# A three-block transformer kernel on one core: plain gate products, an earlier addition and reordered products in its last stage, and two earlier loads before its fifth stage

**Profiler page.** How to read it: one execution, slowest core, us unless ns; L and a number is a source line. 1 busy time by engine, 2 the same in 40 slices (tenths; PEclk the granted TensorE clock), 3 DMA queues, 4 the chain that set the end, 5 groups by cost and what they waited for, 6 DMA issues and landing times. The chain is left out here.

```text
span 3175.9 us, 93258 instructions
## 1 busy us (share of the span) xinstructions
PE 3072.8 (97%) x36544; PEld 2419.5 (76%) x36544; DVE 1840.6 (58%) x3427; ACT 1500.3 (47%) x3683; POOL 578.0 (18%) x1413
## 2 busy tenths in 40 slices
PE   8999999999999999999999999899999999899986
PEld 6888887767777777777777888677888887788875
DVE  5656668478888888888875544413333333454442
ACT  4555555377777777777773222213333333122110
POOL 0000001055555545555540000000000002100000
PEclk9999999999999999999999999999999999999998
DMA  5333333566666666766666433222333336543201
GB/s 201 100 107 94 112 93 100 165 205 218 213 208 210 213 210 211 217 213 209 212 205 195 119 112 113 76 97 88 99 114 98 98 98 213 149 120 108 77 7 46
DMA packets 505145, 456.03 MB, mean 144 GB/s; under 512 B 34049, under 2 KB 468737, under 8 KB 499842
## 3 DMA queue, kind: packets, MB, share of 16 engines
q1 hardware_dynamic: 471490, 362.87, 37.3%
q0 software_dynamic: 33344, 88.46, 8.7%
HBM read 321.10 MB, written 130.02 MB: 142 GB/s over the span
## 5 line engine op out<-in xcount | busy, mean ns | idle before, releaser
L816 PEld LDWEIGHTS ps_o<-weights_t,v_all 32*128 32x128 f32 x17408 | 509.1, 186 | 107.1 <-issue 107.1
L816 PE MATMUL ps_o<-weights_t,v_all 32*128 32x128 f32 x17408 | 557.8, 276 | 2.7 <-ACT o_t L716 1.8
L800 PE MATMUL ps_scores<-k_slot,q_slot 128*32 128x288 f32 (+1 forms) x8192 | 525.9, 396 | 7.1 <-PEq L97 4.7
L705 ACT ACTIVATE probs<-masked,shift 128x544 f32<-128x544 f32 x512 | 382.9, 748 | 244.3 <-DVE shift L751 242.1
L751 DVE CUSTOM_DVE_ANT_0 masked<-ps_scores,reach,scale_now 128x544 f32<-128x544 f32 x512 | 390.1, 762 | 168.1 <-PE ps_scores L800 165.0
L800 PEld LDWEIGHTS ps_scores<-k_slot,q_slot 128*32 128x32 f32 x8192 | 241.4, 110 | 200.9 <-issue 8.9
L764 DVE STREAM_TRANSPOSE weights_t<-probs 128x544 f32<-128x544 f32 x512 | 377.0, 737 | 23.5 <-ACT probs L710 10.5
L710 ACT ACTIVATE probs<-probs,inv 128x544 f32<-128x544 f32 x512 | 375.8, 734 | 0.0
L84 POOL COPY k_slot<-k_pool 128x256 f32 x1024 | 358.2, 409 | 36.0 <-issue 35.4
L906 ACT ACTIVATE s_h_hi<-s_h_raw 128x2048 fp32r<-128x2048 f32 x64 | 122.8, 1919 | 508.9 <-PE s_ps L60 489.6
L58 PE MATMUL ps_proj<-w_hi,x_hi 128*128 128x512 f32 x768 | 310.0, 404 | 22.9 <-DVE w_lo L390 12.9
(11 more groups left out here) (181 smaller groups left out, 4602.1 us busy)
## 6 DMA issues: line engine op xcount, KB each, us to landing
v_all<-vpool_in SPq DMA_DIRECT2D x1024, 128.0 KB, 3.0
qT_scratch<-turned SPq DMA_DIRECT2D x64, 512.0 KB, 3.2
q_slot<-qT_scratch POOLq DMA_DIRECT2D x64, 512.0 KB, 3.5
oT_scratch<-o_t POOLq DMA_DIRECT2D x128, 256.0 KB, 5.1
s_h_raw<-oT_scratch SPq DMA_DIRECT2D x32, 1024.0 KB, 5.7
aT_scratch<-s_o_t SPq DMA_DIRECT2D x32, 1024.0 KB, 5.6
s_h_raw<-aT_scratch SPq DMA_DIRECT2D x32, 1024.0 KB, 5.8
w_raw<-w_in SPq DMA_DIRECT2D x12, 1024.0 KB, 6.1
```

The lines of the kernel that those rows point to most:

```text
L705: act.activation(probs[:, k % BUF, :], masked[:, k % 2, :], ACT.Exp, bias=shift[:, k % BUF:k % BUF + 1], scale=-1.0, accum_out=total[:, k ...
L800: m = pe.matmul(ps_scores[q * S:(q + 1) * S, k % 2, cols], q_slots[j][:, head, r * S:(r + 1) * S], k_slots[j][:, pages, head * PSIZE:(head ...
L816: m = pe.matmul(ps_o[:, q, 0:GS], v_all[rows, j, t, e * D:(e + 1) * D], weights_t[rows, g, :, t * S:(t + 1) * S], start=t == 0, stop=t == NPP)
```

**Old kernel.**

| | us |
|---|---|
| median of three runs | 3175.51 |
| the profiled execution | 3177.39 |
| its span, from the first to the last instruction | 3175.9 |
| TensorE busy in the span | 3072.8 |
| VectorE, ScalarE, GpSimd busy | 1840.6, 1500.3, 578.0 |
| mean granted clock of TensorE | 0.985 of full speed |

**Task.**

```python
x = x + attn(cond(x, Wq, Wk, Wv, Wo, ..., k_cache, v_cache, block_table, lens), w_qkv, w_dense)
x = x + ffn(cond2(x, subjects, weights), W_base, b_base, W_gate, A, B)

def cond2(x, subjects, weights):            # a 32x32 matrix per sequence mixes its 32 tokens
    return einsum('bct,bcd->bdt', x, weights[subjects])

def ffn(x, W_base, b_base, W_gate, A, B):   # E = 8 experts of rank R = 16, two per token
    result = einsum('bnd,od->bno', x, W_base) + b_base
    probs = softmax(einsum('bnd,ed->bne', x, W_gate))
    top_p, top_i = top_k(probs, 2);  top_p = top_p / sum(top_p)
    route_w = sum(one_hot(top_i, E) * top_p[..., None], axis=-2)
    hw = einsum('bnd,erd->bner', x, A) * route_w[..., None]
    return result + einsum('bner,eor->bno', hw, B) * SCALING
```

**Modification.** In stage 6 the mixed tile is also copied as it is (`y_plain`, by ScalarE, ahead of the high part), the gate product takes that copy and the unsplit weights in four float32 matmuls instead of twelve, and the low part is subtracted from the copy in SBUF instead of from PSUM. The splits of the gate weights go. In the second part VectorE adds a tile's result first and then makes the low part and the bias of the tile after next; TensorE runs `base(t + 3)` after the low-rank product of tile `t` and `turn(t + 2)`, and three instead of four base products stand ahead of the first two transposes. In the seam, the high part of unit 0 moves one unit earlier on ScalarE, SP loads the heads of unit 3 right behind those of unit 2, ahead of the last store, and the four small tensors are loaded after the first eight units of stage 5.

```diff
@@ over_heads, sync
         load_w(sp, 1, 1)
-        if loads:
-            loads(sp)
...
-                if not (last and k >= UN - 2) and not (seam and first and k == 0):
+                if not (last and k >= UN - 2) and not (seam and first and k < 2):
                     sp.wait_ge(h_lo_done, i * UN + k + 1)
                     load_h(sp, i * 2 + (k + 2) // NT, (k + 2) % NT, k % 2)
         groups(0, True, False)
+        if loads:
+            loads(sp)
@@ stage4, sync
                     if last and k == UN - 1:
                         sp.wait_ge(heads["h_lo_done"], 1)
                         heads["load_h"](sp, 0, 2, 0)
+                        sp.wait_ge(heads["h_lo_done"], 2)
+                        heads["load_h"](sp, 0, 3, 1)
                     sp.wait_ge(o_free, n + 2)
@@ stage4, scalar
-                    if last and k >= UN - 2:
-                        heads["h_high"](act, 0, k - (UN - 2))
+                    if last and k in (UN - 3, UN - 1):
+                        heads["h_high"](act, 0, int(k == UN - 1))
@@ stage6, scalar
                 act.wait_ge(y_done, t + 1)
+                act.activation(y_plain[:, t, :], ps_y[:, t % 4, :], ACT.Copy).then_inc(y_copied, 1)
                 act.activation(y_high[:, t, :], ps_y[:, t % 4, :], ACT.Copy).then_inc(y_hi_done, 1)
@@ stage6, vector
                 dve.wait_ge(y_hi_done, t + 1)
-                dve.tensor_tensor(y_low[:, t, :], ps_y[:, t % 4, :], y_high[:, t, :].bitcast(F32), ALU.subtract).then_inc(y_lo_done, 1)
+                dve.wait_ge(y_copied, t + 1)
+                dve.tensor_tensor(y_low[:, t, :], y_plain[:, t, :], y_high[:, t, :].bitcast(F32), ALU.subtract).then_inc(y_lo_done, 1)
...
             for t in range(TILES):
-                if t + 2 < TILES:
-                    low_of(t + 2)
-                    bias_of(t + 2)
...
                 dve.tensor_tensor(done[:, t % 2, :], x2[:, t, :], ps_y[:, t % 4, :], ALU.add).then_inc(added, 1)
+                if t + 2 < TILES:
+                    low_of(t + 2)
+                    bias_of(t + 2)
@@ stage6, tensor
-                pe.wait_ge(y_lo_done, t + 1)
+                pe.wait_ge(y_copied, t + 1)
                 if t >= 2:
                     pe.wait_ge(g_copied, t - 1)
                 for k in range(KC):
-                    m = split_product(pe, ps_g[:, t % 2, 0:E + ER], y_high[:, t, cols], y_low[:, t, cols],
-                                      wga[1][:, k, :], wga[2][:, k, :], k == 0, k == KC - 1)
+                    m = pe.matmul(ps_g[:, t % 2, 0:E + ER], y_plain[:, t, k * P:(k + 1) * P], wga[:, k, :], start=(k == 0), stop=(k == KC - 1))
...
                 if t >= 4:
-                    pe.wait_ge(y_lo_done, t - 3)
+                    pe.wait_ge(y_hi_done, t - 3)
...
-            for t in range(4):
+            pe.wait_ge(y_lo_done, TILES)
+            for t in range(3):
                 base(t)
             for t in range(2):
                 turn(t)
+            base(3)
             for t in range(TILES):
-                if 1 <= t and t + 3 < TILES:
-                    base(t + 3)
                 pe.wait_ge(hw_lo_done, t + 1)
                 split_product(pe, ps_y[:, t % 4, :], hw_hi[:, t % 2, :], hw_lo[:, t % 2, :], lb[1][:, :], lb[2][:, :],
                               False, True).then_inc(out_done, 1)
                 if t + 2 < TILES:
                     turn(t + 2)
+                if 1 <= t and t + 3 < TILES:
+                    base(t + 3)
```

More of the change, by code:

```diff
@@ L1333, in stage6 @@
         loaded, mix_done, order_set, split_done = f["loaded"], f["mix_done"], f["order_set"], f["split_done"]
-        y_high, y_low = mixed
-        gate_h = hold(nc.sbuf_tensor("s6_gate_h", [P, TILES, E + ER], F32))
+        y_plain, y_high, y_low = mixed
+        gate_h = f["gate_h"]
         pick = [hold(nc.sbuf_tensor(f"s6_pick{k}", [P, TILES, E], F32)) for k in range(4)]
@@ L1347, in stage6 @@
         y_done = hold(nc.semaphore("s6_y_done"))
+        y_copied = hold(nc.semaphore("s6_y_copied"))
         y_hi_done = hold(nc.semaphore("s6_y_hi_done"))
@@ L1468, in _ @@
             pe.wait_ge(mix_done, 1)
-            pe.wait_ge(split_done, 3)
+            pe.wait_ge(split_done, 2)
+            pe.wait_ge(loaded, 64)
             def gate(t):
-                pe.wait_ge(y_lo_done, t + 1)
+                pe.wait_ge(y_copied, t + 1)
                 if t >= 2:
@@ L1475, in gate @@
                 for k in range(KC):
-                    cols = slice(k * P, (k + 1) * P)
-                    m = split_product(pe, ps_g[:, t % 2, 0:E + ER], y_high[:, t, cols], y_low[:, t, cols],
-                                      wga[1][:, k, :], wga[2][:, k, :], k == 0, k == KC - 1)
+                    m = pe.matmul(ps_g[:, t % 2, 0:E + ER], y_plain[:, t, k * P:(k + 1) * P], wga[:, k, :], start=(k == 0), stop=(k == KC - 1))
                 m.then_inc(g_done, 1)
@@ L1594, in build @@
                      lb=[place(nc.sbuf_tensor(f"s6_lb{k}", [P, HID], F32R if k else F32)) for k in range(3)],
-                     wga=[place(nc.sbuf_tensor(f"s6_wga{k}", [P, KC, E + ER], F32R if k else F32)) for k in range(3)],
+                     wga=place(nc.sbuf_tensor("s6_wga", [P, KC, E + ER], F32)),
+                     gate_h=place(nc.sbuf_tensor("s6_gate_h", [P, TILES, E + ER], F32)),
                      bias=place(nc.sbuf_tensor("s6_bias", [P, HID], F32)),
@@ L1603, in build @@
             mixed = [place(nc.sbuf_tensor(f"s6_y_{part}", [P, TILES, HID], F32R)) for part in ("hi", "lo")]
+            place(nc.sbuf_tensor("under_y_plain", [P, 4352], F32))
+            mixed.insert(0, place(nc.sbuf_tensor("s6_y_plain", [P, TILES, HID], F32)))
         hold(nc.sbuf_tensor("lower", [P, 2 * KC * TOK], F32))
@@ L1654, in loads @@
         def loads(sp):
-            sp.dma_start(f["wga"][0][:, :, :].rearrange("p k n -> p (k n)"), a["wga"]).then_inc(f["loaded"], 16)
+            sp.dma_start(f["wga"][:, :, :].rearrange("p k n -> p (k n)"), a["wga"]).then_inc(f["loaded"], 16)
             sp.dma_start(f["wb"][0][:, :, :].rearrange("p k n -> p (k n)"), a["wb"]).then_inc(f["loaded"], 16)
@@ L1682, in high_parts @@
             act.activation(f["wb"][1][:, :, :], f["wb"][0][:, :, :], ACT.Copy).then_inc(f["high_done"], 1)
-            act.activation(f["wga"][1][:, :, :], f["wga"][0][:, :, :], ACT.Copy).then_inc(f["high_done"], 1)
             act.activation(f["lb"][1][:, :], f["lb"][0][:, :], ACT.Copy).then_inc(f["high_done"], 1)
         def low_parts(dve):
-            dve.wait_ge(f["high_done"], 3)
-            for raw, high, low in (f["wb"], f["wga"]):
-                dve.tensor_tensor(low[:, :, :], raw[:, :, :], high[:, :, :].bitcast(F32), ALU.subtract).then_inc(f["split_done"], 1)
+            dve.wait_ge(f["high_done"], 2)
+            raw, high, low = f["wb"]
+            dve.tensor_tensor(low[:, :, :], raw[:, :, :], high[:, :, :].bitcast(F32), ALU.subtract).then_inc(f["split_done"], 1)
             raw, high, low = f["lb"]
```

**After the run.** The edit saved 1.8% of the run time.

The changed kernel takes 3120.67 us (median of four runs, 3116.58 to 3121.3) beside 3176.82 us for the kernel before on the same chip (3174.41 to 3179.27): a ratio of 0.9821, with a 95% interval of 0.9804 to 0.9838. In a second comparison five runs of it gave 3117.48 and nine of before 3179.06 us: 0.9807 (0.9794 to 0.982). The forecast was 3116 us, the range 3108 to 3127. The profiled execution of after took 3116.58 us with a span of 3115.0, so it is 60.9 us shorter in span than before's.

What follows compares the result with a forecast made beforehand. TensorE is busy almost throughout, so time comes only from its waits, lower clock or less work. Gains of 49.5 us in stage 6 and 10 in the seam, 59.5 in all, took the median from 3175.51 to 3116 us; range 3108 to 3127.

Steps and rivals of the forecast that it cites:

- The loop: Stage 6, eleven base-product periods: nothing waits, full clock, period 3.75 us instead of 6.93; gain 35.0 us.
- the second: Rival, stage 6 loop: base products go on waiting for something else, period stays 6.93 us; 3151 us, chance 0.04.
- the fourth rival: Stage 6: the lower clock all through makes the kernel slower, adding 87 us; 3203 us, chance 0.02.
- The gates: Stage 6, first part: four float32 gate matmuls instead of twelve, 0.47 us less a tile; gain 7.0 us.
- The last gate's wait: Stage 6, last gate: waits for gate 13's copy, 2.2 us of work against TensorE's 1.8, leaving 7.0 of 7.5 us.
- The third rival: Stage 6 gates: float32 passes as dear as split matmuls, 7.4 us lost instead of 7.0 gained; 3130 us, chance 0.03.
- The start of the second part: Stage 6, gates' end to first base product needing an addition: 13.3 us instead of 16.4; gain 3.1 us.
- The tail: Stage 6, last base product's start to the end: 9.6 us instead of 14.0; gain 4.4 us.
- The seam: Start of the down projection: 2.7 us wait goes, some 2.2 of 8.6 us stay; gain 10 us (5 to 14.7).
- the first rival: Seam: the wait only changes its name, no gain there; 3126 us, chance 0.08.
- the step with which that paragraph begins: Seam: unit 0's earlier high part removes the 2.7 us wait and lower clock; units 0 and 1 run 4.4 us earlier.
- The small loads: Stage 5: four small tensors, 1.8 MB, moved later, costed at nothing; up to 6 us once if cover were missing.

Runs made afterwards that it cites:

- e1: Changed kernel with only VectorE's order undone (low part and bias of tile t + 2 again ahead of tile t's addition): 3121.78 us.
- e3: Changed kernel with both VectorE's and TensorE's loop orders undone, three base products ahead of the first transposes kept: 3159.46 us.
- e2: Changed kernel with only TensorE's loop order undone (next base product again ahead of the low-rank product): 3131.53 us.
- e7: Changed kernel with the gates as before (twelve split matmuls, split gate weights, no plain copy): 3124.98 us.
- e9: Changed kernel with the seam's loads as before, only unit 0's early high part kept: 3122.75 us in one run.
- e10: Changed kernel with unit 0's high part as late as before, the seam's changed loads kept: 3115.25 us in one run.
- e12: Changed kernel with the four small loads ahead of the first group again, early high part and early unit 3 heads kept: 3124.92 us in one run.
- e11: Changed kernel with unit 3's heads requested as late as before, early high part and later small loads kept: 3124.91 us in one run.
- e5: The changed kernel run once more, with nothing changed: 3117.48 us.

**Why the prediction was right, point by point.**

*The loop.* The mechanism held, and both parts of the price with it: the waits and the lower clock behind them. Forecast 35.0 us, measured 36.9; the period was taken at 3.75 us and is 3.58. Two sizes were off. The transpose got 0.25 us, but the next matmul starts 0.03 us behind it (3072.62 and 3072.65 above), and the whole tile is only 0.15 us longer than the 3.43 given to its fifteen matmuls. And 3.75 leans towards the 3.82 of a tile with a restart, which the new order doesn't have. The prediction named VectorE's queue first as the cause and didn't divide the gain between the two orders; alone, TensorE's brings 36.2 us (e1 against e3) and VectorE's 25.4 (e2 against e3). With no wait for `added` and the clock at 1.00, the second and the fourth rival fell.

*The gates.* Forecast 7.0 (3.4 to 7.5), measured 6.1 by e7. A tile fell by 0.41 us rather than 0.47: the gate takes 0.93 us for the 0.91 estimated, and the mix 0.89 for 0.86, so that the two last 1.82 us and not 1.77. The last gate's wait is 0.35 us, for the copy of an earlier one, as the working said. The third rival fell, and the group above shows why: a plain gate matmul is two records (128 for 64), not four, and a record costs 0.93 / 8 = 0.116 us, the price of one split matmul (1.38 / 12 = 0.115). Eight records stand against twelve. The Trainium skill's four passes ("FP8 and Floating Point Precision", "TensorE Precision Notes") don't show in the trace as four records; I had priced each pass as one split matmul, and that was the rival's error.

*The start of the second part.* Forecast 13.3 us and a gain of 3.1; measured 13.06 and 3.5 (from 16.53). TensorE and VectorE do meet: with VectorE's old order (e1) it is 14.14. With both orders back (e3) it is 14.11, so the other 2.4 us come from the part of the change that e3 keeps, three base products instead of four ahead of the first transposes.

*The tail.* Forecast 9.6 us and a gain of 4.4; measured 10.13 and 3.9. The chain is the one that was forecast, with the last addition waiting 0.76 us for a store's buffer; the last base product and the product of tile 13 take 4.16 us up to the addition instead of 3.64. With four buffers it is 9.51. What the forecast didn't see is why before's tail was so long: its last base product ran at the lower clock, behind the last of the waits (window, columns as in the earlier trace rows):

```profile
3161.88:3165.50 3.62, 3.62 (x9) 2.90 (x10) 0.00 (x0) 0.00 (x0) 0.00 (x0) 0.55 0.19 72
```

In e3, with the same orders, the last tile had 1.00, and the tail took 12.33 us. So 1.7 of the 3.9 us hang on which tiles got the lower clock, and the orders bring 2.2: VectorE's 0.9 (e1) and TensorE's 1.3 (e2).

*The seam.* Forecast 10 us (5 to 14.7), measured 10.8. Brought to the same start (1.8 us earlier), the weights' load went out at 2691.1 (forecast: the store lands at 2690.4), ScalarE had them at 2696.0 (2695.3), and unit 3 started at 2702.1 (2701.4); the wait left there was 2.15 us (2.2). So the chain was right link by link, and the first rival fell. Unit 3 starts 8.8 us earlier after the last scores (39.46 us instead of 48.29); the other 2.0 us of the 10.8 are the lower clock behind the old wait (0.50 from 2711 to 2715 us in before, 1.00 behind the wait of 2.15), of which the forecast had given 0.8 and at most 1.7. Also right, but worth nothing by itself, is the step with which that paragraph begins: the wait ahead of unit 0 went and unit 1 starts 4.4 us earlier (13.39 us after the last scores instead of 17.75), but e9 and e10 show that the 4.4 us given for it are not a gain of their own, since unit 3's head sets when the down projection goes on. The small loads were costed at nothing in their new place, and no wait appears behind them there. The forecast gave them no part in the gain either: it is under 1 us beside the early request (e12), and 5.7 without it (e11).

*The sum.* 59.5 forecast; 62.7 by stretches, of which some 1.6 are the clock at the start of stage 6 and 1.7 that of before's last tile. The terms were off by 0.4 to 1.9 us and not all to one side (loop, start and seam too low, gates and tail too high), so some of it cancels: 1.7 us are left of 4.5. The medians fell by 56.2 us in the first comparison and 61.6 in the second; the runs of one kernel differ by 5 to 10 us, as where the profiled run of e5 came to stage 4's last scores at 2670.45 us and that of after at 2664.47.

**What to carry to other kernels.**

When an engine waits for an answer from another, look first for work of its own that can stand between the question and the answer: reordering the waiting engine freed the whole loop here (76.3 to 39.4 us), reordering the answering one only part of it (50.2). Price such a wait with its restart and with the lower clock behind it, which together were three quarters as much as the wait (16.1 us against 20.8). At a seam follow the chain behind the last wait to its first link, the transfer that is requested late or lies behind others, and try the edits one at a time: an earlier start of the consumer is worth nothing while that chain sets the end, and two edits that shorten the same chain don't add.

**What the runs showed of the hardware that was not expected.**

**The clock after a wait.** The prediction expected about half of the lower clock to stay in the seam. After waits of 1.66 and 2.15 us (after) and of 1.83 and 2.42 us (e5) the windows behind them are at 1.00. Two windows behind the wait of 2.75 us in e10 and one around the 10.22 us in e9, columns as in the earlier trace rows:

```profile
2667.00:2669.00 2.00, 1.98 (x7) 1.58 (x8) 1.92 (x3) 0.00 (x0) 0.00 (x0) 0.73 1.03 354
2669.00:2671.00 2.00, 2.00 (x6) 1.60 (x5) 1.28 (x2) 1.25 (x2) 0.00 (x0) 0.50 0.96 348
```

```profile
2705.00:2715.00 10.00, 7.59 (x22) 6.00 (x23) 9.09 (x7) 1.94 (x2) 0.17 (x1) 0.59 0.40 110
```

Yet in the loop of before and of e3 waits of only 1.89 us, one in every tile, are followed by the lower clock in seven of ten and in eight of eleven tiles, and waits of 0.73 us in every tile (e2) by none. The length of one wait alone doesn't decide it, and no run here isolates what does.

**The same wait with two outcomes.** Ahead of the first mix TensorE waits 3.0 us in every kernel. The first three mixes in after and in e5, the same kernel run again:

```profile
3022.73 2.92 PE L1489 MATMUL s_ps_y<-s_mix_bd,x 128*128 128x128 f32 x24 [2.99 <-PEq L1706]
```

```profile
3029.15 4.35 PE L1489 MATMUL s_ps_y<-s_mix_bd,x 128*128 128x128 f32 x24 [3.00 <-PEq L1706]
```

One starts at the full clock (1.00 from 3022.73 to 3025.49 us) and the other at 0.65 (3029.15 to 3033.30), 1.63 us longer in the stretch (29.70 against 31.33). Of the thirteen profiled runs of after and its variants four had the first and nine the second. So 1.6 us of after's profiled gain are chance. The Trainium skill says in "TensorE: Matmul & The Clock Gate", Part 1, that the number of slow matmuls at a kernel's start varies between runs of one kernel. These rows agree, though here the start is that of a stage, after a wait.
